# First attention's projections as a pipeline over single token tiles

### What is the reference?

```python
# x: (2, 1024, 256), ctx: (2, 64, 192); 4 heads of 64
latents = layernorm_no_affine(x)
xn = layernorm(ctx, ln_x_g, ln_x_b)
ln = layernorm(latents, ln_l_g, ln_l_b)
q  = ln @ Wq.T
k, v = split(concat([xn @ Wkv.T, ln @ Wlkv.T], axis=1))
qn = rmsnorm_per_head(q, qn_g) * 64 ** -0.5
kn = rmsnorm_per_head(k, kn_g)
attn = softmax(masked(qn @ kn.T))            # 1024 x 1088 for each batch and head
x = x + (attn @ v) @ Wo.T + bo
x = x + top2_of_8_ffn(layernorm(x))          # and a shared expert
x = x + cross_attention(layernorm(x), ctx)
x = x + expert_choice_ffn(x)
```

### What was edited?

The projections become a pipeline over single tiles, written out in Python for all 16 tiles. While tile n is projected, tile n+2 is transposed and split, and the heads of tile n-2 are transposed. q and k are multiplied by their reciprocal norm straight out of PSUM and written twice side by side (`dup`, 8 blocks a tile); these float32 blocks are transposed, and the high and low parts are made from the transposed result, where the gain of q and k is one column. ACT scales the transposed tokens in place of DVE, DVE makes the low part of the values in place of POOL, and the copies `xt`, `qkv` and `ckv` fall away. In the prologue the first four tiles of tokens are loaded, measured and normalized ahead of the others, three weight loads are issued by ACT's queue, and DVE splits the weights of q, k and v. The loops over groups of the attention are written out as well. The removed lines are those of the kernel above and are mostly left out here.

```diff
-            for g in range(GROUPS):
-                sp.dma_start(x[:, g * GT:(g + 1) * GT, :], x_tiled[:, g * GT:(g + 1) * GT, :]).then_inc(s["x_in"], 16)
+            def load_tokens(g):
+                sp.dma_start(x[:, g * GT:(g + 1) * GT, :], x_tiled[:, g * GT:(g + 1) * GT, :]).then_inc(s[f"x_in{g}"], 16)
+            load_tokens(0)
             sp.dma_start(xc[:], ap["ctx"]).then_inc(s["consts"], 16)
...
-            sp.dma_start(qk_gain[:], ap["qk_gain"].partition_broadcast(P)).then_inc(s["consts"], 16)
-            sp.dma_start(bo[:], ap["bo0"].partition_broadcast(P)).then_inc(s["consts"], 16)
+            sp.dma_start(qk_col[:], ap["qk_col"]).then_inc(s["consts"], 16)
             sp.dma_start(mask_u8[:], ap["mask"]).then_inc(s["consts"], 16)
-            sp.dma_start(wkvx[:], ap["wkvx"]).then_inc(s["w_in"], 16)
-            sp.dma_start(wqkv[:], ap["wqkv"]).then_inc(s["w_in"], 16)
-            sp.dma_start(wo[:], ap["wo0"]).then_inc(s["w_in"], 16)
+            load_tokens(1)
+            load_tokens(2)
+            load_tokens(3)
+            sp.dma_start(bo[:], ap["bo0"].partition_broadcast(P)).then_inc(s["wo_in"], 16)
...
+            def low_tokens(n):
+                pool.wait_ge(s["lnh_s"], n + 1)
+                pool.tensor_tensor(lnl[:, n % GT], lnf[:, n % GT], lnh[:, n % GT].bitcast(F32), ALU.subtract).then_inc(s["lnl_s"], 1)
+            def reciprocal_rms(n):
+                pool.wait_ge(s["ss_s"], n + 1)
+                pool.tensor_scalar(rms[:, n % GT, :], ssq[:, n % GT, :], 1.0 / HD, RMS_EPS ** 2, ALU.mult, ALU.max).then_inc(s["rms0"], 1)
+                pool.wait_ge(s["rms0"], n + 1)
+                pool.tensor_tensor(rms[:, n % GT, :], rms[:, n % GT, :], neg_half[:, 0:2 * H], ALU.pow).then_inc(s["rms_s"], 1)
+            for g in range(2):
+                inverse_group(0, g, 1.0 + LN_EPS, LN_EPS * LN_EPS)
+            low_tokens(0)
+            low_tokens(1)
+            for g in range(2, GROUPS):
+                inverse_group(0, g, 1.0 + LN_EPS, LN_EPS * LN_EPS)
...
+            for b in range(B):
+                if b:
+                    low_tokens(b * BT)
+                    low_tokens(b * BT + 1)
+                for j in range(BT):
+                    n = b * BT + j
+                    reciprocal_rms(n)
+                    if j + 2 < BT:
+                        low_tokens(n + 2)
+                    if n == 2:
+                        pool.wait_ge(s["wsp_h"], 3)
+                        pool.tensor_tensor(wo_l[:], wo[:], wo_h[:].bitcast(F32), ALU.subtract).then_inc(s["wsp_l"], 1)
+                if b == 0:
+                    pool.wait_ge(s["wo_in"], 32)
+                for gg in range(GPB):
                     g = b * GPB + gg
                     for t in range(GT):
...
+                        pool.tensor_tensor(x[:, g * GT + t, :], x[:, g * GT + t, :], bo[:], ALU.add).then_inc(s["xb_s"], 1)
...
+            act.dma_start(wkvx[:], ap["wkvx"]).then_inc(s["wx_in"], 16)
+            act.dma_start(wqkv[:], ap["wqkv"]).then_inc(s["wq_in"], 16)
+            act.dma_start(wo[:], ap["wo0"]).then_inc(s["wo_in"], 16)
+            def tokens_scaled(n):
+                act.wait_ge(s["tp"], n + 1)
+                for k in range(KC):
+                    act.activation(lnf[:, n % GT, k, :], psum[:, 4 + n % 2, k * P:(k + 1) * P], ACT.Identity,
+                                   bias=ln_b[:, k:k + 1], scale=ln_g[:, k:k + 1]).then_inc(s["lnf_s"], 1)
+            def tokens_high(n):
+                act.wait_ge(s["lnf_s"], (n + 1) * KC)
+                copy(lnh[:, n % GT], lnf[:, n % GT], "lnh_s")
+            def squares(n):
+                act.wait_ge(s["qkv_s"], n + 1)
+                if n >= 2:
+                    act.wait_ge(s["ss_s"], n - 1)
+                act.activation(sq[:, n % 2, :], psum[:, n % 2, :], ACT.Square).then_inc(s["sq_s"], 1)
+            def values_high(n):
+                copy(v[:, n % BT, :, 0:HD], psum[:, 2 + n % 2, 0:D].rearrange("p (h d) -> p h d", h=H), "vh_s")
+            def heads(bank):
+                return psum[:, bank, :].rearrange("p (h k) -> p h k", h=H)
+            def queries_high(n):
+                act.wait_ge(s["qT_t"], n + 1)
+                cols = slice(n % BT * P, (n % BT + 1) * P)
+                copy(qT[:, :, cols], heads(6), "qh_s")
+            def keys_high(n):
+                act.wait_ge(s["kT_t"], n + 1)
+                cols = slice(n % BT * P, (n % BT + 1) * P)
+                act.activation(kT[:, :, 0, cols], heads(7), ACT.Identity, bias=zeros[:, 0:1], scale=k_gain[:]).then_inc(s["kh_s"], 1)
+            act.wait_ge(s["consts"], 7 * 16)
+            tokens_scaled(0)
+            act.wait_ge(s["wx_in"], 16)
             copy(wkvx_h[:], wkvx[:], "wsp_h")
+            tokens_high(0)
+            act.wait_ge(s["wq_in"], 16)
             copy(wqkv_h[:], wqkv[:], "wsp_h")
...
             act.wait_ge(s["c_dve"], 5)
...
+            tokens_scaled(1)
+            tokens_high(1)
             act.wait_ge(s["c_pe"], 2)
...
+            for b in range(B):
+                if b:
+                    for n in range(b * BT, b * BT + 2):
+                        tokens_scaled(n)
+                        tokens_high(n)
+                for j in range(BT):
+                    n = b * BT + j
+                    if j + 2 < BT:
+                        tokens_scaled(n + 2)
+                    squares(n)
+                    values_high(n)
+                    if j + 2 < BT:
+                        tokens_high(n + 2)
...
+                    if j >= 2:
+                        queries_high(n - 2)
+                        keys_high(n - 2)
+                for n in range((b + 1) * BT - 2, (b + 1) * BT):
+                    queries_high(n)
+                    keys_high(n)
...
+            def sums_of_squares(n):
+                dve.wait_ge(s["sq_s"], n + 1)
+                dve.tensor_reduce(ssq[:, n % GT, :], sq[:, n % 2, :].rearrange("p (h d) -> p h d", d=HD), AX.X,
+                                  ALU.add).then_inc(s["ss_s"], 1)
+            def values_low(n):
+                dve.wait_ge(s["vh_s"], n + 1)
+                vt = v[:, n % BT, :, :]
+                dve.tensor_tensor(vt[:, :, HD:P], psum[:, 2 + n % 2, 0:D].rearrange("p (h d) -> p h d", h=H),
+                                  vt[:, :, 0:HD].bitcast(F32), ALU.subtract).then_inc(s["vl_s"], 1)
+            def doubled(o, src, scale, n):
+                twice = (P, n, 2, HD)
+                return dve.tensor_tensor(o.rearrange("p h (r d) -> p h r d", r=2),
+                                         src.rearrange("p (h d) -> p h d", d=HD).unsqueeze(2).broadcast_to(twice),
+                                         scale.unsqueeze(2).unsqueeze(3).broadcast_to(twice), ALU.mult)
+            def rms_scaled(n):
+                dve.wait_ge(s["rms_s"], n + 1)
+                doubled(dup[:, n % 3], psum[:, n % 2, :], rms[:, n % GT, :], 2 * H).then_inc(s["dup_s"], 1)
+            def heads_of(bank, parts=slice(0, P)):
+                return psum[parts, bank, :].rearrange("p (h k) -> p h k", h=H)
+            def queries_low(n):
+                low = slice(HD, P)
+                cols = slice(n % BT * P, (n % BT + 1) * P)
+                dve.wait_ge(s["qh_s"], n + 1)
+                dve.tensor_tensor(qT[low, :, cols], heads_of(6, low), qT[low, :, cols].bitcast(F32), ALU.subtract).then_inc(s["ql_s"], 1)
+            def keys_low(n):
+                cols = slice(n % BT * P, (n % BT + 1) * P)
+                dve.wait_ge(s["kh_s"], n + 1)
+                dve.scalar_tensor_tensor(out=kT[:, :, 1, cols], in0=heads_of(7), scalar=k_gain[:], in1=kT[:, :, 0, cols].bitcast(F32),
+                                         op0=ALU.mult, op1=ALU.subtract).then_inc(s["kl_s"], 1)
+            dve.wait_ge(s["x_in0"], 16)
+            statistics(0, 0, x)
+            dve.wait_ge(s["consts"], 7 * 16)
...
+            normalized(0, 0, x)
             dve.wait_ge(s["c_pool"], 2)
...
+            dve.wait_ge(s["x_in1"], 16)
+            statistics(0, 1, x)
...
+            dve.wait_ge(s["wsp_h"], 1)
+            dve.tensor_tensor(wkvx_l[:], wkvx[:], wkvx_h[:].bitcast(F32), ALU.subtract).then_inc(s["mask_s"], 1)
+            dve.wait_ge(s["wsp_h"], 2)
+            dve.tensor_tensor(wqkv_l[:], wqkv[:], wqkv_h[:].bitcast(F32), ALU.subtract).then_inc(s["wqk_l"], 1)
             dve.wait_ge(s["c_act"], 1)
...
+            dve.tensor_tensor(cl[:], cf[:], ch[:].bitcast(F32), ALU.subtract).then_inc(s["mask_s"], 1)
+            normalized(0, 1, x)
+            for g in range(2, GROUPS):
+                dve.wait_ge(s[f"x_in{g}"], 16)
+                statistics(0, g, x)
...
+            for b in range(B):
+                for j in range(BT):
+                    n = b * BT + j
+                    sums_of_squares(n)
+                    values_low(n)
+                    if n == 0:
+                        context_doubled()
+                    if j >= 2:
+                        queries_low(n - 2)
```

(165 more changed lines are left out.)

168 lines of the change are left out of this document (17 added, 151 removed).

### Where does the old version spend its time?

How to read it: one execution, slowest core, us unless ns; L and a number is a source line. 1 busy time by engine, 2 the same in 40 slices (tenths; PEclk the granted TensorE clock), 3 DMA queues, 4 the chain that set the end, 5 groups by cost and what they waited for, 6 DMA issues and landing times.

```text
span 1308.5 us, 20846 instructions
## 1 busy us (share of the span) xinstructions
PE 1006.1 (77%) x6890; PEld 918.3 (70%) x6891; DVE 754.9 (58%) x1607; ACT 547.7 (42%) x1203; POOL 416.7 (32%) x354
## 2 busy tenths in 40 slices
PE   1568888766888858999999999991374416999993
PEld 0457777655777756999999999981363215888983
DVE  5676767476766765533333333335655784887671
ACT  2455656455664635323434444431253303345340
POOL 5450010055001022174423333307612012646542
PEclk9869999967999999999999999995687757999997
DMA  9500000000001001022323223103104202545522
GB/s 312 205 0 1 1 1 1 3 1 0 1 10 61 1 1 69 10 104 97 105 104 108 104 104 108 36 33 120 47 1 162 67 5 94 135 141 118 169 30 25
DMA packets 44384, 88.22 MB, mean 67 GB/s; under 512 B 6866, under 2 KB 37714, under 8 KB 42002
## 3 DMA queue, kind: packets, MB, share of 16 engines
q1 hardware_dynamic: 27938, 45.41, 10.2%
q0 software_dynamic: 10896, 36.84, 10.1%
q10 hardware_dynamic: 5472, 4.98, 1.1%
HBM read 57.00 MB, written 30.21 MB: 67 GB/s over the span
## 4 chain that ended last, share of the span: by engine, by line
PE 53%; issue 20%; DVE 13%; POOL 6%; DMA 3%; ACT 3%; SPq 1%; POOLq 0%; DVEq 0%; ACTq 0%
PE psum L1643 31%; PE psum L1884 9%; PE psum L2076 7%; PE psum L1872 3%; PE psum L1732 1%; DVE pT_l L1171 1%; DVE reached L1521 1%; DVE xn L1012 1%; POOL y_got L595 1%; POOL rms L505 1%; DMA y_got<-expert_results,slot 1%; DVE hot L1572 1%; DMA gate_w<-in_gate 1%; POOL oT_l L527 1%; POOL v L515 1%
## 5 line engine op out<-in xcount | busy, mean ns | idle before, releaser
L1171 DVE TENSOR_TENSOR pT_l<-psum,pT_h 128x384 fp32r<-128x384 f32 x192 | 100.8, 550 | 64.5 <-ACT pT_h L659 64.5
L1732 PE MATMUL psum<-ident,prob 128*128 128x128 f32 x576 | 92.4, 278 | 51.2 <-DVE pT_l L1171 42.5
L1349 DVE TENSOR_TENSOR hT_l<-psum,hT_h 128x384 fp32r<-128x384 f32 x108 | 55.3, 552 | 123.7 <-ACT hT_h L659 123.7
L527 POOL TENSOR_TENSOR oT_l<-oT,oT_h 128x256 fp32r<-128x256 f32 x32 | 23.6, 738 | 291.4 <-ACT oT_h L659 291.4
L1732 PEld LDWEIGHTS psum<-ident,prob 128*128 128x128 f32 x576 | 65.8, 140 | 68.6 <-issue 48.5
L659 ACT ACTIVATE pT_h<-psum 128x384 fp32r<-128x384 f32 x192 | 87.8, 489 | 58.2 <-PE psum L1732 58.2
L1643 PE MATMUL psum<-w_h,xbT_h 128*128 128x320 f32 (+1 forms) x304 | 101.8, 335 | 0.9 <-issue 0.8
L1643 PE MATMUL psum<-kT,qs 128*128 128x384 f32 x384 | 98.5, 387 | 4.1 <-ACT qs L659 4.1
L1643 PE MATMUL psum<-w_h,xbT_l 128*128 128x320 f32 (+1 forms) x304 | 98.6, 324 | 0.0
L1643 PE MATMUL psum<-w_l,xbT_h 128*128 128x320 f32 (+1 forms) x304 | 98.0, 322 | 0.0
L1344 DVE TENSOR_TENSOR hid<-psum,silu 128x384 f32<-128x384 f32 x108 | 55.7, 523 | 73.3 <-PE psum L1643 56.5
(11 more groups left out here) (379 smaller groups left out, 3148.7 us busy)
## 6 DMA issues: line engine op xcount, KB each, us to landing
w_raw<-in_experts POOLq DMA_DIRECT2D x8, 2176.0 KB, 8.9
v_raw<-in_experts SPq DMA_DIRECT2D x8, 2048.0 KB
expert_rows<-zeros SPq DMA_DIRECT2D x1, 6144.0 KB, 24.6
expert_results<-zeros SPq DMA_DIRECT2D x1, 6144.0 KB, 41.0
xb<-expert_rows SPq DMA_DIRECT2D x39, 128.0 KB, 2.0
expert_results<-y_sb ACTq DMA_DIRECT2D x38, 128.0 KB, 1.7
w_raw<-in_experts SPq DMA_DIRECT2D x1, 2176.0 KB, 8.9
x<-in_x SPq DMA_DIRECT2D x4, 512.0 KB, 5.4
```

The source lines that it names most:

```text
L1171: dve.tensor_tensor(pT_l[:, c * CK:(c + 1) * CK, cols], psum[:, 6 + bank, 0:PIECE].rearrange("p (k c) -> p k c", k=CK), pT_h[:, c * CK:(c ...
L1349: dve.tensor_tensor(hT_l[:, 3 * c:3 * c + 3, :], psum[:, 5 + c, 0:3 * P].rearrange("p (k c) -> p k c", k=3), hT_h[:, 3 * c:3 * c + 3, :].b ...
L1732: last = pe.transpose(psum[:, bank, k * P:(k + 1) * P], prob[:, u % 3, (c * CK + k) * P:(c * CK + k + 1) * P], ident[:])
```

### How fast was the old version?

| what | value |
|---|---|
| time, median of 3 runs | 1310.63 us (1308.38 to 1311.35) |
| time of the profiled execution | 1310.1 us |
| its span on the core | 1308.5 us |
| PE busy | 1006.1 us, 77% |
| DVE busy | 754.9 us, 58% |
| ACT busy | 547.7 us, 42% |
| POOL busy | 416.7 us, 32% |
| mean granted TensorE clock | 0.906 of full speed |

### What happened to the run time?

The edit saved 2.6% of the run time.

The kernel took 1276.14 us (median of 4 runs, 1274.83 to 1277.33) against 1310.45 us before on the same chips: a ratio of 0.9735 with a 95% interval of 0.9713 to 0.9757, or 34.3 us less. The forecast was 1281 us.

What follows compares the result with a forecast made beforehand. It took latency, with fill and drain paid four times and no engine full, to bound the projections; about 23 us (batch 0), 5 (batch 1) and 2 (loops) sum to 30 us saved, giving 1281 us, range 1264 to 1300.

Steps and rivals of the forecast that it cites:

- filling and draining four times: Both projection stages: no engine is full, time goes into latency, and fill and drain are paid four times.
- 23 us for batch 0: Prologue and projections of batch 0: 28 + 7 x 5.1 + 6 = 70 to 75 us instead of 96.8.
- 5 for batch 1: Projections of batch 1: 8 filling, 36 tiles, 5 draining, 49 to 50 us instead of 54.5.
- 2 for loops written out: Loops written out in place of counted ones: may give 2 us more.
- The period: Projection pipeline, time per tile: DVE busy 4 to 4.5 us instead of 4.7, with waits 5.1 us.
- The prologue: Before batch 0's projections: first product near 21 us instead of 44.3, pipeline settling near 28 us.
- The other side: Projections: clock stays at half, transposes do not overlap products, period 8 us, kernel 1318 us; chance of slower 0.05.

### Why was the prediction right?

**The main cause: overlap.** The forecast held that the old projections lost their time in filling and draining four times, not on a full engine. That is where most of the gain lay. With the changed kernel made to fill and drain anew for every four tiles, the work of each tile untouched, it took 1301.2 us, which gives back 25.1 us of the 34.3 us won (1310.45 to 1276.14 us). Batch 1's projections went from 44.4 to 55.5 us and batch 0's first scores from 72.6 to 84.9 us, with DVE's busy time in batch 1 unchanged (29.6 and 29.7 us). So the fall of DVE's work there from 41.3 us is not what shortened the stage by itself: the work is less in both, and without overlap 11.1 of the stage's 15.8 us come back. At most 2 of these 11.1 us are due to the half clock (0.50 granted) in which PE started again after the drain. The other 4.7 us of the stage were not taken apart.

**The total was close in part by luck.** The forecast had 23 us for batch 0, 5 for batch 1 and 2 for loops written out, 30 us in all. The traces show 25.3 and 15.8 us won, 5.5 us lost in the attentions and 2.0 us behind them, 33.7 us of the span by unrounded figures: the surplus of batch 1 and the loss of the attentions cancel for the most part.

**The total of batch 0 was right by errors that cancelled.** Forecast: first projection near 21 us, steady from 28 us, seven periods of 5.1 us, 6 us of drain, first scores at 70 to 75 us (the terms add up to 69.7). Measured: first projection at 26.2 us, first doubled product done at 34.0 us, the eighth at 64.0 us (4.3 us a tile, with the context's keys in between), and 8.6 us for the drain with two late groups of normalizations, 72.6 us. So the start came 6 us late, the seven periods took 5.7 us less, and the drain 2.6 us more; with all normalizations ahead it took 5.7 us. The first projection was put 5 us too early because the path to it has more steps than one load and one normalization: the chain goes on through a table load of 1.28 us on ACT before the first scaling, the high parts, the 1.76 us split of the weights on DVE, and the context's products.

**The period was the term that was mis-sized.** 5.1 us a tile was forecast, from 4 to 4.5 us of DVE work (4.7 before) with waits added; it is 3.93 us in batch 1. DVE's five operations of a tile take 1.23 + 0.68 + 0.41 + 0.69 + 0.75 = 3.76 us one by one, overlap a little, and leave 0.28 us of idle time. That is one half of why batch 1 saved 15.8 us and not 5: its tiles took 27.5 us in place of 36, against 11.1 in place of 8 for the fill and 5.7 in place of 5 for the drain. The other half is the old stage itself: it was taken as 54.5 us, from 264.0 to 318.5 us, but from the last output of the attention to the next scores it is 60.2 us, and 3.0 us of this DVE stood idle between the loops, which the trace calls issue.

**What bounds the period now.** The chain of waits points at POOL's power, 1.67 us of each 3.93. With the power replaced by a multiplication the period fell by 0.36 us only and DVE was busy 94% of the time. The Trainium skill (Perfetto Trace Analysis, Identifying the Most-Contended Engine) calls the engine of highest occupancy the most contended, and occupancy a fair measure for DVE; the trace agrees, with DVE busy 23.71 us of 27.51 us even before the power was taken away, and POOL 18.12. The power counted for more only while the pipeline fills: 2.5 us before the third tile. (The third tile came 3.9 us earlier in that run, but 1.4 us of this lie ahead of any power and went with a granted clock of 1.00 in place of 0.76.)

**The prologue gained less than forecast, and mostly for other reasons.** The forecast had the first projection come at 21 us instead of 44.3, with tokens and weights loaded ahead and not behind "sixteen normalizations, 10.7 us". It came at 26.2 us. With the old order put back under the new pipeline it came at 31.8 us, so the order is worth 5.6 of these 18.1 us; the kernel took 1280.8 us, and the first scores came only 3.2 us later, since the normalizations then left the drain. The sixteen normalizations took 5.2 us there. They took 10.7 us before because POOL was splitting weights at the time: with those two subtractions put back on POOL as well, the normalizations took 10.42 us, the first scores came another 4.2 us later, and the kernel took 1283.0 us. A mean of 0.67 us an instruction hid it: fourteen took 0.4 us and two took 3.74 and 2.56 us. The Trainium skill (SBUF — State Buffer, Who interferes with whom) says that DVE and GpSimd share a pair of ports under an exclusive lock, and that in DVE's two-port modes, which `tensor_scalar` can enter, the second to issue fully blocks. Two held instructions among fourteen of the usual length agree with such a block; an even slowing of all sixteen, which that run was expected to show, does not fit them.

Fills and drains for every four tiles (12.3 us), the order of the prologue (3.2) and POOL's splits (4.2) make 19.7 of the 25.3 us of batch 0, if they add up. No run took the rest alone. In the old trace the context's keys stood between the last normalization and the first token copy, from 34.6 to 41.1 us, on DVE; in the new one they run between tiles. That this is the rest is argued, not shown.

**Written-out loops were forecast to give 2 us; the attention lost 5.5.** Each attention went from about 161.4 to 164.2 us although its operations are the same and as long. With the number of the batch and the counter of its groups put back into registers in the attention alone, the two attentions took 163.2 and 162.0 us, the hand-over of products to DVE was short again (0.04 us in place of 0.11), PE's wait behind it was that of the kernel before (5.3 us in place of 9.6), and the kernel took 1272.4 us, 3.7 us less. So the form in which waits and addresses are given cost about 3 of the 5.5 us; the rest was not found, nor why a wait on a constant is handed over later here. What the written-out projections won, perhaps the 3.0 us between the loops, no run takes alone.

**The other side did not come.** It needed TensorE to stay at the half clock, where a tile's products were to take 3.9 us, and its transposes not to overlap. The price was right: twelve products took 3.98 us at a granted clock of 0.50 in batch 1 of the kernel before. But the four transposes of a tile's queries took 0.60 us together in the changed kernel, not four times 0.3. The clock granted in batch 1's stage rose from 0.70 to 0.88, and between 247.9 and 275.4 us, with PE busy 21.65 of 27.51 us, it was 0.98 of full speed: near the 2.4 GHz level. It fell to 0.50, the 1.2 GHz level, in the drain, where PE was busy 1.95 of 5.74 us:

```profile
247.85:275.36 27.51, 21.65 (x134) 18.19 (x134) 23.71 (x33) 16.47 (x36) 18.12 (x21) 0.98 0.00 1
275.36:281.10 5.74, 1.95 (x9) 1.60 (x9) 3.59 (x5) 2.83 (x4) 1.48 (x3) 0.50 0.00 0
```

### What carries over to other kernels?

Where no engine of a stage is full, count the fills and drains: here one more of each cost 11 to 12 us, three periods of the steady state, at the same work, and up to 2 us of this was the clock that fell in the drain. Take the period of a pipeline from the engine with most work per item, and use the chain of waits to see what could hold it up, not what it costs: an operation of 1.67 us on the chain was worth 0.36 us a period. When a stage gets shorter in an experiment, look at the granted clock before the first changed instruction: here 1.4 us of the gain lay there. Before a slow group of instructions is moved or hidden, look at its least and most durations: a doubled mean may be two blocked instructions, and the cure is on the other engine.

### What did the runs show of the hardware?

Two normalizations on DVE of 0.4 us each lasted 3.74 and 2.56 us beside two subtractions on POOL, in the kernel before, and 3.55 and 2.42 us in the run that put them back; with the same order of the prologue and the splits on DVE none was over 0.41 us. Each held normalization ended 0.15 us after one of the subtractions. A tile's twelve products took 2.40 us at a granted clock of 1.00, and 4.22 and 3.98 us at 0.50. In the attention, a scaling that waits on several semaphores started 0.11 us after the last product with constants and 0.04 us after it with values computed from a register. Between two loops with register counters, DVE stood 3.0 us with nothing that the trace shows to wait for.
